# Six spills and 512-byte stack reads for a batch's score stacks, with a new order of all operations

## Chip, cores and metric

One Trainium2 chip, one of its cores. The metric is the time of one execution of the program on the device, in microseconds (us), as the median of its runs.

## What is computed

Eight independent batches go through two blocks. Each begins as a pair of 128 x 256 tiles (channels x tokens), `x` and `ctx`. Cut to what matters:

```python
# block L0: cross-attention, C=128 channels, T=256 tokens, H=16 heads of 8
q  = layer_norm((zt + pos).T);  kv = layer_norm((za + pos).T)
Q, K, V = split(q @ Wq), split(kv @ Wk), split(kv @ Wv)
y  = merge(softmax(Q @ K.T / sqrt(8)) @ V) @ Wo
r  = y + q
x1 = (gelu(layer_norm(r) @ W1 + b1) @ W2 + b2 + r).T
# block L1: RWKV-like, E=256 channels, 128 time steps, 32 heads of 8
xn = ln(x1); sx = shift(xn) - xn
x5 = xn + sx * (maa_stack + tanh((xn + sx*maa_x) @ maa_w1) @ maa_w2)   # five mixes
w  = exp(-exp(time_decay + tanh(x5[1] @ decay_w1) @ decay_w2))
r, k, v, g = x5[3] @ Wr.T, x5[0] @ Wk.T, x5[2] @ Wv.T, silu(x5[4] @ Wg.T)
s[t+1] = k v + w s[t];  out = r . (u*k*v + s)                          # a scan over time
x2 = x1 + group_norm(out) * g @ Wo.T
y  = x2 + sigmoid(xr @ Wr2.T) * (square(relu(xk @ Wk2.T)) @ Wv2.T)      # channel mixing
```

## The kernel before

A batch passes through five stages. **a**: add the position table (`zsum`), layer norm (`centre`, `dev`, `var`, `rstd_a`, `spread`, `nrm`, `affine`), `qk` and `v`. Q and K are split into three bf16 parts (`high`, `middle`, `parts`, by way of `left`), so that six products of bf16 parts stand for one in fp32. **g**: for each of 16 heads the scores as rows of a stack of 62 (48 of them the six products' parts, 8 dims each), of which DVE takes the maximum (`top`, L839); these go back into the stack as two more rows (`guard`). **h**: the scores again, transposed, `probs` (exp on ACT), sums, `wo`, a second layer norm, `ffn1`, `gelu`, `ffn2`, up to `x1`. **r**: the first norm of block L1, `sx1`, `maa1`, `maa2`, `maa3`, the `mix` parts, `mixed`, `vg`, `rk`, the decays, the copies of v (`values`, `v_rep`), `kv` on POOL, `scan` twice on DVE and `rst_low`, `rst_high` (L939), the scan's products with r. **o**: `read`, `heads`, `hrs`, `attn`, `agg`, `o_wo`, `x2`, the second norm, `xkr`, `ff_in`, `kk`, `ff_out`, `y`, `yo`, `store`.

The stages of consecutive batches run interleaved: in a steady cycle a of one batch, g, h, r and o of four earlier ones are in flight. The order is a table. `AT` gives each operation of a stage, for each engine, an offset, and `BEGIN` gives each stage of each batch a start; every engine's program walks the sum of the two in rising order, so an engine issues its instructions strictly in that order and waits on semaphores for the others. The numbers are no times: only the order on each engine has an effect, and an operation that waits holds up all that stands behind it on its engine.

A stack's way: ACT and DVE write `parts` (128 channels x 256, bf16); SP writes them to the DRAM tensor `stacks` (`spill`, L334, twelve transfers a batch: one for each of six rows on the q and on the k side, 64 KB each); when all twelve have landed SP reads q and k stacks back in four transfers (`stack`, L343), each into 48 partitions, a partition being one run of 8 heads x 256 = 4,096 bytes. The weights Wq and Wk are stored with their columns in the order (head parity, dim, head pair), so that this run is contiguous in DRAM. `stack` also waits until the h stage two batches back has read the buffer. `high` of the next batch waits until the spills have landed.

PSUM couples the stages: a and g share the banks `a_even` and `a_odd`, so `top` 0 of batch n waits for `left` and `v_pad` of batch n+1, and `centre` of batch n+2 waits for `guard` of batch n. `top` j waits until DVE is done with `top` j-2. `gelu` needs ACT's gelu table and `probs` the exp table; `to_gelu` (L672) and `to_exp` (L681) load them, 1.3 us each.

Of the kernel before, what the change touches and what calls it, by code (L numbers as in the profile page):

```python
# [46 lines left out]
for _n, _w in WEIGHTS:  # L47
# [7 lines left out]
    "a": (0, 516, 1450, 2311, 3056, 3784, 4503, 5224),  # L55
    "g": (1541, 2452, 3232, 3965, 4632, 5355, 6096, 6856),
    "h": (2395, 3135, 3868, 4576, 5300, 6034, 6762, 7507),
    "r": (3077, 3800, 4519, 5244, 5978, 6692, 7433, 8294),
    "o": (3856, 4576, 5303, 6037, 6752, 7513, 8354, 9406),
# [5 lines left out]
        "SP": {"load": 0, "spill": (530, 598, 956), "stack": 1021},  # L65
        "PE": {"centre": 615, "var": 686, "spread": 756, "qk": 788, "v": 815},
        "ACT": {"dev": 608, "affine": 706, "high": 723, "v_pad": 766, "middle": 1051},
        "POOL": {"zsum": 588, "rstd_a": 1069},
        "DVE": {"var_a": 682, "nrm": 726, "left": 834, "parts": 1072},
    },  # L70
    "g": {
        "SP": {"guard": 12},
        "PE": {"top": (0, 7, 44, 44, 133, 150, 201, 228, 266, 295, 305, 324, 342, 364, 373, 385), "guard": 411},
        "DVE": {"top": (3, 8, 83, 86, 130, 153, 202, 271, 282, 282, 317, 325, 349, 373, 383, 385), "guard": 408},
    },
    "r": {
        "SP": {"values": 0, "v_rep": (0, 117)},
        "PE": {"turn1": 168, "maa1": 263, "maa2": 359, "maa3": 393, "vg": 450, "rk": 531, "decay1": 565, "decay2": 622, "own": 717},
        "ACT": {"xt1": 203, "tanh1": 321, "vt": 440, "gate": 515, "rk": 572, "decay1": 586, "decay2": 623, "own": 749},
        "POOL": {"rstd1": 488, "kv": (982, 999), "rst_low": 1162},  # L80
        "DVE": {"norm1": 109, "xh1": 151, "sx1": 201, "mix": (354, 367, 389), "mixed": 403, "ruk": 667, "gate": 1032, "scan": (685, 755),
            "rst_high": 790},
    },
    "o": {
        "SP": {"store": 908},
        "PE": {"bonus": 23, "read": (34, 71), "turn_read": 81, "turn_att": 329, "o_wo": 382, "turn2": 437, "ff_in": 614, "ff_out": 659},
# [53 lines left out]
def build(nc, x, ctx_in, weights, vecs, pos, first, out):  # L140
    with ExitStack() as stack:
# [173 lines left out]
        def _(sp):  # L315
# [5 lines left out]
            for at in ticks():  # L321
# [7 lines left out]
                for part in range(3):  # L329
                    if a := due(at, "SP", "spill", part):  # L330
                        sp.wait_ge((s_high, s_middle, s_parts)[part], a.n + 1)
                        for side, which in enumerate((Q_ROWS, K_ROWS)):
                            for row in range(PRODUCTS)[which[part]]:
                                sp.dma_start(stacks[a.p, side, :, row], parts[:, part, side, :]).then_inc(s_spilled[a.p], 16)  # L334
# [757 lines left out]
```

## Time and profile before

| | |
|---|---|
| Median of 2 runs | 477.48 us (475.17 and 479.8) |
| The profiled execution's own time | 474.55 us |
| Its span, first to last instruction | 472.8 us |
| PE busy, instructions | 352.9 us, 75%, 2400 |
| DVE busy | 289.8 us, 61%, 623 |
| ACT busy | 215.7 us, 46%, 473 |
| POOL busy | 145.1 us, 31%, 103 |
| Mean granted clock of TensorE | 0.858 of full |
| DMA: packets, MB | 25,969, 29.76 |

The span is what the trace shows; 1.75 us of the execution lie around it. A row of the timeline has the start, the duration, the engine (PE, PEld for its weight loads, DVE, ACT, POOL; SPq is SP's DMA queue), the line of the kernel, what it writes from what, and in brackets how long the engine idled before and what ended that. Nearly everything of one engine runs in order, so a wait named there holds up what follows.

### The profile page before, as it was taken

Reading aid. Unit: us, or ns where it says so; the run is one execution under the profiler, and the core shown is the slowest. Engines: PE = TensorE matmul, PEld = TensorE weight load, DVE = VectorE, ACT = ScalarE, POOL = GpSimd, SP = SyncE. Lnnn points to the kernel's source line nnn. Section 1 sums busy time; section 2 is a strip of 40 time slices with the busy share of each in tenths; the row PEclk is TensorE's granted clock in tenths of the full one; section 3 lists DMA queues with packets and bytes.
Section 4 is the critical chain, followed back from the end, with each engine's and each line's share of the span. In section 5 each row is a group of like instructions: output and inputs, shape, how many; then the busy total and the mean of one; then the engine's idle time right before and its main releaser. Section 6 shows DMA issues by size and latency. Waiting matters only on the chain.

```text
span 472.8 us, 6548 instructions
## 1 busy us (share of the span) xinstructions
PE 352.9 (75%) x2400; PEld 223.1 (47%) x2400; DVE 289.8 (61%) x623; ACT 215.7 (46%) x473; POOL 145.1 (31%) x103
## 2 busy tenths in 40 slices
PE   1556677789988988898888788878987986584224
PEld 0442243545564656456555555564653465363013
DVE  3016437247578957985698479848968635575621
ACT  0231045472286446645764666366446547123010
POOL 7100001101255142515241614064142425507230
PEclk9966559877988998999999999989998799788555
DMA  7335312321431143215221510340040040004000
GB/s 246 140 86 136 69 32 59 68 52 28 101 83 44 44 96 79 53 31 142 61 58 50 142 35 23 101 91 2 12 101 1 1 112 0 1 17 105 1 1 11
DMA packets 25969, 29.76 MB, mean 63 GB/s; under 512 B 4304, under 2 KB 22096, under 8 KB 25808
## 3 DMA queue, kind: packets, MB, share of 16 engines
q1 hardware_dynamic: 25792, 25.86, 22.3%
q10 hardware_dynamic: 144, 3.47, 1.9%
q8 instruction: 19, 0.31, 0.3%
q14 instruction: 14, 0.11, 0.1%
HBM read 20.80 MB, written 8.39 MB: 62 GB/s over the span
## 4 chain that ended last, share of the span: by engine, by line
PE 38%; DVE 27%; issue 13%; ACT 10%; POOL 5%; DMA 2%; SPq 2%; POOLq 0%; ACTq 0%; DVEq 0%
DVE top L839 6%; PE h_sum L473 4%; PE o_bank L388 4%; DVE mixed L904 3%; DVE st L935 3%; PE r_two L528 3%; PE r_one L381 3%; PE a_odd L417 2%; PE r_one L394 2%; PE r_two L381 2%; PE h_even L461 2%; DVE st L939 2%; PE a_even L440 2%; DMA v_rep<-values 2%; PE a_odd L440 1%
## 5 line engine op out<-in xcount | busy, mean ns | idle before, releaser
L839 DVE TENSOR_REDUCE top<-a_even 128x2 f32<-128x512 f32 x64 | 43.9, 687 | 17.8 <-PE a_even L440 8.8
L802 POOL TENSOR_TENSOR hrs<-hvar,mhalf 128x32 f32<-128x32 f32 x8 | 43.6, 5454 | 34.3 <-DVE hvar L958 34.3
L654 ACT ACTIVATE probs<-h_even 128x512 f32<-128x512 f32 x64 | 38.2, 598 | 30.0 <-PE h_even L461 19.6
L839 DVE TENSOR_REDUCE top<-a_odd 128x2 f32<-128x512 f32 x64 | 43.8, 684 | 6.2 <-PE a_odd L440 4.2
L935 DVE TENSOR_TENSOR_SCAN st<-dec_rep,v_rep 128x1024 f32<-128x1024 f32 x16 | 39.8, 2489 | 6.4 <-POOL v_rep L795 5.6
L795 POOL TENSOR_TENSOR v_rep<-v_rep,rk 128x1016 f32<-128x1016 f32 x16 | 39.4, 2464 | 0.0
L654 ACT ACTIVATE probs<-h_odd 128x512 f32<-128x512 f32 x64 | 38.3, 598 | 2.3 <-PE h_odd L461 2.0
L473 PE MATMUL h_sum<-probs,v_pad 128*32 128x256 f32 x512 | 36.6, 408 | 0.1
L440 PE MATMUL a_even<-k_stack,q_stack 62*128 62x256 bf16 x128 | 27.3, 297 | 9.6 <-DVE top L839 6.8
L461 PE MATMUL h_even<-q_stack,k_stack 64*128 64x256 bf16 x128 | 27.4, 298 | 4.5 <-ACT probs L654 4.1
L440 PE MATMUL a_odd<-k_stack,q_stack 62*128 62x256 bf16 x128 | 27.3, 297 | 4.0 <-DVE top L839 4.0
L461 PE MATMUL h_odd<-q_stack,k_stack 64*128 64x256 bf16 x128 | 27.4, 298 | 0.4
L778 POOL TENSOR_TENSOR zsum<-xin,pe_tab 128x512 f32<-128x512 f32 x8 | 10.6, 1319 | 50.0 <-DMA xin<-in_ctx 49.9
L794 POOL COPY v_rep<-initial 128x8 f32<-128x8 f32 x16 | 3.2, 198 | 66.3 <-ACT rk L711 42.2
L799 POOL TENSOR_TENSOR st<-st,rk 128x1024 f32<-128x1024 f32 x8 | 19.0, 2374 | 13.7 <-DVE st L935 13.7
L473 PEld LDWEIGHTS h_sum<-probs,v_pad 128*32 128x32 f32 x512 | 14.0, 113 | 14.1 <-issue 7.0
L787 POOL TENSOR_TENSOR rstd_r<-var_r,mhalf 128x1 f32<-128x1 f32 x8 | 4.4, 552 | 52.7 <-DVE var_r L882 52.7
L805 POOL TENSOR_TENSOR rstd_o<-var_o,mhalf 128x1 f32<-128x1 f32 x8 | 4.4, 553 | 52.5 <-DVE var_o L975 52.5
L904 DVE SCALAR_TENSOR_TENSOR mixed<-r_one,vec,sx 128x128 f32<-128x128 f32 x48 | 13.8, 343 | 10.8 <-PE r_one L394 10.6
L406 PE MATMUL a_even<-zsum,W 128*128 128x512 f32 x16 | 10.5, 746 | 12.2 <-POOL zsum L778 9.7
L440 PEld LDWEIGHTS a_even<-k_stack,q_stack 62*128 62x128 bf16 x128 | 8.5, 97 | 23.3 <-DVE top L839 16.5
L394 PE MATMUL r_one<-th,W 128*128 128x128 f32 x96 | 17.7, 332 | 0.5 <-ACT th L692 0.5
(160 smaller groups left out, 803.3 us busy)
## 6 DMA issues: line engine op xcount, KB each, us to landing
v_rep<-values SPq DMA_DIRECT2D x16, 511.5 KB, 5.4
stacks<-parts SPq DMA_DIRECT2D x96, 64.0 KB, 2.1
W<-in_weights ACTq DMA_DIRECT2D x1, 3392.0 KB, 11.2
q_stack<-stacks SPq DMA_DIRECT2D x16, 192.0 KB, 3.4
k_stack<-stacks SPq DMA_DIRECT2D x16, 192.0 KB, 4.3
xin<-in_x SPq DMA_DIRECT2D x8, 128.0 KB, 2.4
xin<-in_ctx SPq DMA_DIRECT2D x8, 128.0 KB, 2.2
values<-vt SPq DMA_DIRECT2D x8, 128.0 KB, 1.8
```

The source lines that it names most:

```text
L381: mm = pe.matmul(dst[:, m * 128:(m + 1) * 128], w(name, half * E + m * 128, 128), src[:, half, :], start=half == 0, stop=half == 1)
L394: mm = pe.matmul(dst[:, half * 128:(half + 1) * 128], w(f"maa_w2_{group}", half * 128, 128), th[:, group // 4, :], start=True, stop=True)
L440: mm = pe.matmul(a_score[head % 2][:, j * T:(j + 1) * T], q_stack[g.p][e:e + TOP_ROWS, head // 2, j * 128:(j + 1) * 128], k_stack[g.p][e:e ...
L461: mm = pe.matmul(h_score[head % 2][:, j * T:(j + 1) * T], k_stack[h.p][e:e + GUARD_ROWS, head // 2, j * 128:(j + 1) * 128], q_stack[h.p][e ...
L473: mm = pe.matmul(h_sum[quad * QUAD:(quad + 1) * QUAD, half * T:(half + 1) * T], v_pad[h.ring][:, j, HEAD_ORDER[four * 4 + quad], :], probs ...
L654: act.activation(flat(probs[turn % PROBS][:, :, :]), h_score[HEAD_ORDER[turn] % 2][:, :], ACT.Exp, scale=SCORE_SCALE).then_inc(s_probs, 1)
L795: pool.tensor_tensor(kv[:, half, :, 1:NT], v_rep[:, half, :, 1:NT], rk[r.p][:, 1, half, None, 0:NT - 1].broadcast_to([128, S1, NT - 1]), A ...
L799: pool.tensor_tensor(st[:, 0, :, :], st[:, 0, :, :], rk[r.p][:, 0, 0, None, :].broadcast_to([128, S1, NT]), ALU.mult).then_inc(s_rst_low, 1)
L802: pool.tensor_tensor(hrs[:, :], hvar[:, :], mhalf[:, :], ALU.pow).then_inc(s_hrs, 1)
L839: dve.tensor_reduce(top[:, :, head], a_score[head % 2][:, :].rearrange("p (a t) -> p a t", a=2), AX.X, ALU.max).then_inc(s_top, 1)
L904: ins = dve.scalar_tensor_tensor(out=mixed[:, group, half, :], in0=src[:, col:col + 128], scalar=v(f"stack{group}_{half}"), in1=sx[:, half ...
L935: dve.tensor_tensor_scan(flat(st[:, half, :, :]), flat(dec_rep[r.p][:, half, :, :]), flat(kv[:, half, :, :]), 0.0, ALU.mult, ALU.add).then ...
```

## The change

*Fewer transfers.* `stacks` gets the shape (2, 2, C, products, T): for each channel its six rows side by side. One spill then writes a part into all the rows that it belongs to, by reading it with a step of zero: two of three rows, two of two and two of one, six a batch. The waits on `s_spilled` count 6 for 12. The columns of Wq and Wk stay in their natural order, and a stack read picks its channels by a stride: one partition is gathered from 8 runs of 512 bytes.

*A new order.* All of `BEGIN` and `AT` are replaced. On PE a steady cycle keeps its sequence of stages, with these moves: `read` 0 and 1 and `turn_read` of o come ahead of the first tops; `vg` of r comes behind top 7 and ahead of `o_wo`; `rk` stands behind top 13 where it stood behind top 15 and `guard`'s transpose; that transpose now follows `wo`. On DVE: `norm1` directly behind `rst_high`; `xh1` and `heads` ahead of the tops (two tops stood there before in most cycles); six tops, the three mixes, `attn` and `mixed` without anything between; `gate`, `parts`, `agg` and the remaining tops behind `mixed`. On ACT: `decay2` (with `dec_rep`) ahead of `dev` of the a stage; `kk` always ahead of `to_gelu`; `high` behind `to_exp` and `own`. In the last two g stages (g6, g7), three tops ahead of the mixes and thirteen behind `agg`, `guard` behind the first scan. In the first h stage `ffn1`, `gelu` and `ffn2` come ahead of `affine` and `qk` of batch 3. On SP the loads of the next inputs come earlier, `spill` 0 goes ahead of `values`, `spill` 1 behind `v_rep`, and in the ramp `stack` of batch 2 goes ahead of `guard` of batch 1. POOL's sequence in a steady cycle is unchanged.

```diff
 BEGIN = {
-    "a": (0, 516, 1450, 2311, 3056, 3784, 4503, 5224),
-    "g": (1541, 2452, 3232, 3965, 4632, 5355, 6096, 6856),
-    "r": (3077, 3800, 4519, 5244, 5978, 6692, 7433, 8294),
+    "a": (0, 569, 1463, 2444, 3138, 3880, 4609, 5331),
+    "g": (2190, 3227, 4009, 4745, 5483, 6199, 7038, 7766),
+    "r": (3886, 4630, 5358, 6079, 6824, 7550, 8320, 9082),
...
 AT = {
...
-        "ACT": {"xt1": 203, "tanh1": 321, "vt": 440, "gate": 515, "rk": 572, "decay1": 586, "decay2": 623, "own": 749},
+        "ACT": {"xt1": 214, "tanh1": 268, "vt": 335, "gate": 434, "rk": 446, "decay1": 510, "decay2": 558, "own": 729},
...
-        "DVE": {"norm1": 109, "xh1": 151, "sx1": 201, "mix": (354, 367, 389), "mixed": 403, "ruk": 667, "gate": 1032, "scan": (685, 755),
-            "rst_high": 790},
+        "DVE": {"norm1": 0, "xh1": 91, "sx1": 171, "mix": (287, 290, 295), "mixed": 304, "ruk": 609, "gate": 463, "scan": (610, 682),
+            "rst_high": 716},
...
-        stacks = nc.dram_tensor("stacks", (2, 2, 2 * D0, PRODUCTS, H0 // 2, T), BF16, kind="Internal").ap()
+        stacks = nc.dram_tensor("stacks", (2, 2, C, PRODUCTS, T), BF16, kind="Internal").ap()
...
                         for side, which in enumerate((Q_ROWS, K_ROWS)):
-                            for row in range(PRODUCTS)[which[part]]:
-                                sp.dma_start(stacks[a.p, side, :, row], parts[:, part, side, :]).then_inc(s_spilled[a.p], 16)
+                            rows = which[part]
+                            sp.dma_start(stacks[a.p, side, :, rows, :], parts[:, part, side, None, :].broadcast_to([128, len(range(PRODUCTS)[rows]), T])
+                                         ).then_inc(s_spilled[a.p], 16)
...
-                    sp.wait_ge(s_spilled[a.p], dma(a, 12))
+                    sp.wait_ge(s_spilled[a.p], dma(a, 6))
                     for side, dst in enumerate((q_stack, k_stack)):
                         for e in range(2):
                             sp.dma_start(dst[a.p][64 * e:64 * e + SCORE_ROWS, :, :],
-                                         stacks[a.p, side, e * D0:(e + 1) * D0].rearrange("d r i t -> (d r) i t")).then_inc(s_stacked[a.p], 16)
+                                         stacks[a.p, side].rearrange("(i e d) r t -> e (d r) i t", e=2, d=D0)[e]).then_inc(s_stacked[a.p], 16)
...
-                        act.wait_ge(s_spilled[1 - a.p], dma(BATCHES[a.n - 1], 12))
+                        act.wait_ge(s_spilled[1 - a.p], dma(BATCHES[a.n - 1], 6))
...
-    for n in ("Wq", "Wk"):
-        put(n, L0[n].reshape(C, H0 // 2, 2, D0).transpose(0, 2, 3, 1).reshape(C, C))
-    put("Wv", L0["Wv"])
+    for n in ("Wq", "Wk", "Wv"):
+        put(n, L0[n])
```

## Rows read from the trace of the kernel before

**Rows 1.** Busy time by stretch: us; busy (instructions) per engine; PEclk, DMA share, GB/s
```profile
210.00:255.00 45.00, 39.01 (x300) 25.90 (x296) 34.46 (x76) 25.90 (x59) 16.86 (x11) 0.96 0.29 72
```

**Rows 2.** Timeline of DVE, `rst_high` of r0, r2 to r7: start, us, what
```profile
140.78 1.23 DVE L939 TENSOR_TENSOR st<-st,rk 128x1024 f32<-128x1024 f32 x1
...
233.25 1.22 DVE L939 TENSOR_TENSOR st<-st,rk 128x1024 f32<-128x1024 f32 x1
...
278.26 1.22 DVE L939 TENSOR_TENSOR st<-st,rk 128x1024 f32<-128x1024 f32 x1
...
320.74 1.22 DVE L939 TENSOR_TENSOR st<-st,rk 128x1024 f32<-128x1024 f32 x1
...
361.14 1.23 DVE L939 TENSOR_TENSOR st<-st,rk 128x1024 f32<-128x1024 f32 x1
...
401.40 1.22 DVE L939 TENSOR_TENSOR st<-st,rk 128x1024 f32<-128x1024 f32 x1
...
440.15 1.22 DVE L939 TENSOR_TENSOR st<-st,rk 128x1024 f32<-128x1024 f32 x1
```

**Rows 3.** Waits of SP's queue: waiting line, releaser, total us, times, longest
```profile
SPq L354 <- ACT vt L698: 139.3, 8, 37.3
```

**Rows 4.** Timeline of SP, ACT and PE from the first spill on
```profile
24.32 7.70 SPq L334 DMA_DIRECT2D stacks<-parts  x12
...
33.57 0.81 SPq L343 DMA_DIRECT2D q_stack<-stacks  x2
...
36.57 0.60 ACT L631 ACTIVATE parts<-a_even 128x512 bf16<-128x512 f32 x1 [2.16 <-PE a_even L423]
...
37.42 0.57 ACT L639 ACTIVATE v_pad<-a_odd 128x64 f32<-128x64 f32 x4 [0.26 <-PE a_odd L427]
...
39.53 0.28 PE L440 MATMUL a_even<-k_stack,q_stack 62*128 62x256 bf16 x1 [2.14 <-DMA k_stack<-stacks]
```

**Rows 5.** DMA queue, 24.4 to 33.5 us (spills): packets, MB, share of 16 engines
```profile
q1 hardware_dynamic: 1728, 0.79, 33.7%
```

**Rows 6.** The same, 47.4 to 52.9 us (stack reads)
```profile
q1 hardware_dynamic: 256, 0.79, 65.4%
```

**Rows 7.** The page's DMA part, the whole run
```profile
q1 hardware_dynamic: 25792, 25.86, 22.3%
```

**Rows 8.** Timeline of all engines, x1 of h0 and `rk` of r0
```profile
96.37 0.48 DVE L870 SCALAR_TENSOR_TENSOR x<-h_sum,vec,res 128x256 f32<-128x256 f32 x1 [3.21 <-PE h_sum L514]
...
123.93 2.05 PE L381 MATMUL r_two<-mixed,W 128*128 128x128 f32 x16
```

**Rows 9.** The same, the cycle of r3
```profile
239.97 0.18 DVE L958 TENSOR_SCALAR hvar<-hsum 128x32 f32<-128x32 f32 x1
...
250.79 1.54 DVE L913 TENSOR_TENSOR mixed<-mixed,xt 128x640 f32<-128x640 f32 x2
...
259.26 1.95 PE L381 MATMUL r_two<-mixed,W 128*128 128x128 f32 x16
...
266.65 0.79 SPq L343 DMA_DIRECT2D q_stack<-stacks  x2
...
267.28 1.99 ACT L725 ACTIVATE dec_rep<-dec 128x1016 f32<-128x1016 f32 x2
...
269.29 1.28 ACT L672 ACT_TABLE_LOAD   x1
...
271.93 1.10 PE L388 MATMUL o_bank<-W,kk 128*128 128x256 f32 x4 [1.42 <-ACT rr L754]
...
280.23 0.27 PE L440 MATMUL a_even<-k_stack,q_stack 62*128 62x256 bf16 x1 [0.18 <-DVE left L831]
```

**Rows 10.** The page's costliest groups: count | busy, mean ns | idle before
```profile
L839 DVE TENSOR_REDUCE top<-a_even 128x2 f32<-128x512 f32 x64 | 43.9, 687 | 17.8 <-PE a_even L440 8.8
```

**Rows 11.** Timeline of all engines, cycles of r5 and r6
```profile
349.36 0.41 DVE L845 TENSOR_SCALAR guard<-a_even 16x256 bf16<-16x256 f32 x1 [0.48 <-PE a_even L447]
...
394.77 1.28 ACT L672 ACT_TABLE_LOAD   x1
```

## What the rows say of the change

> **What bounds the kernel now.** I read the busy time by stretch first. In one steady batch, 210 to 255 us, PE is busy 39.0 of 45 us and DVE 34.5, and PE's clock is near full [rows 1]. No engine is full, so PE could at best give back some 6 us a batch, and only where an order leaves fewer waits. Next the clock of the pipeline itself: `rst_high`, the last scan product of a batch, starts once a batch, and the distance between two starts is the cost of one cycle [rows 2]. Two cycles from 140.78 to 233.25 take 46.2 each, then come 45.0, 42.5 (no new batch enters), 40.4, 40.3 and 38.8 (no scores left). So 140.8 us are ramp, 299.4 are seven cycles, and 32.6 are the last batch alone.
>
> SP, whose issues the change halves, is no bound in the steady part: it stood 139 us in front of `values` waiting for ACT's `vt` [rows 3]. What is saved on SP's queue there is waited for again at the same place. It can count only where SP's work is on the path, and that is once, in the ramp, before the first scores.
>
> **The ramp: spills and stack of batch 0.** Twelve spills start at 24.32 and hold SP for 7.70 us (0.64 each); the stack reads start at 33.57; the first score matmul follows 5.96 us later, at 39.53 [rows 4]. Afterwards six spills are issued: 6 x 0.64 = 3.9 us, so to 28.2, and with the 1.55 that the last spill took to land before (24.32 + 7.70 to 33.57), 29.7. The bytes and the number of 512-byte pieces written stay at 1,536 a batch (three or two rows go in one transfer), so the bound on the other side is that an issue is priced by its pieces: then 7.7 us again and nothing saved. I take 3.9, since the row prices an issue.
>
> The reads change from 192 pieces of 4,096 bytes a batch to 1,536 of 512. In the spill window the queue had 33.7% of 9.1 us x 16 engines for 1,728 packets, 28 ns each, or 32 if the 1,536 large ones are charged with everything [rows 5]. In the stack window 65.4% of 5.5 x 16 = 57.6 us went into 256 packets, almost all into the 192 of 4,096 bytes: about 290 ns each [rows 6]. So the reads cost 192 x 290 / 16 = 3.5 us of moving now, and 1,536 x 32 / 16 = 3.1 us if a 512-byte read is priced like a 512-byte write. With the queue's mean packet over the whole run, 22.3% of 472.8 x 16 over 25,792 = 65 ns [rows 7], it would be 6.2 us. At the far end, 290 ns whatever the size, it is 27.8 us. I take 32 to 65: same size, other direction. The part of the 5.96 us that isn't moving is 2.5, so the stack would be there at 29.7 + 2.5 + 3.1 = 35.3, or 38.4 at 65 ns.
>
> The row prices eight 512-byte pieces at 256 ns, a little under one of 4,096 at 290. The Trainium skill speaks against this edit: "DMA: Bandwidth & Descriptors", section "Why small descriptors are slow (HBM only)", puts a fixed cost of about 3 cycles on each packet beside one cycle for 32 bytes; as an estimate from that page, eight of 512 bytes take 152 cycles against 131 for one of 4,096, so the reads would take 1.16 x 3.5 = 4.1 us and not 3.1. The first scores would still not wait for them.
>
> They wait for something else, too: `top` of batch 0 also needs `left` and `v_pad` of batch 1, and that `v_pad` ends at 37.42 + 0.57 = 37.99 [rows 4]. So the first matmul moves from 39.53 to 38.0: **-1.5** (bounds: -1.5 and, with 7.7 us of issues and 65 ns, 33.5 + 2.5 + 6.2 = 42.2, +2.7). From there to the first h stage both orders on PE, ACT and DVE agree.
>
> **The ramp: batch 0's h and r.** The new order puts `ffn2` of h0 before `qk` of a3, which now stands ahead of it together with ACT's `affine`, two activations that are each at most the 0.60 of one twice their size [rows 4]; x1 ends at 96.37 + 0.48 = 96.85 [rows 8] and is to come 1 us earlier. Then the mixes of r0 come ahead of later tops as below, on DVE and on PE, and `rk` of r0 starts at 123.93 [rows 8], and is to gain another 1 us. I take **-2.0** (bounds 0, where the tops in front of `rk` take it back, and -3.5).
>
> **A steady cycle** (233.25 to 278.26, [rows 2, 9]). *Middle.* From the end of `heads` (239.97 + 0.18 = 240.15) to the end of `mixed` (250.79 + 1.54 = 252.33) DVE holds eight tops, `gate`, `parts` and `agg` beside `sx1`, the mixes and `attn`. The new order leaves six tops there and puts `gate`, `parts` and `agg` behind `mixed`. A top is 0.69 [rows 10]; `gate` and `agg` are ops of 128x256 like x1's, 0.48 [rows 8], `parts` has a top's size: 2 x 0.69 + 2 x 0.48 + 0.69 = 3.0 leave, of which I count 0.5 as coming back in waiting for `maa2`. `vg`, `values` and the copies of v start some 2.5 us earlier. But `rk`, at 259.26, stands on PE behind all the tops, and in the new order behind top 13. From the end of `mixed` to it are 6.9 us now, with six tops; then there are eight, and `parts` and `agg`: 2 x 0.69 + 0.69 + 0.48 = 2.5 more. What left comes back: **0** at `rk`. *Tail.* In this cycle the table load for gelu (1.28 at 269.29) stands in front of `kk`, and `ff_out` waits for `rr` till 271.93, its last 1.42 idle; `spread`, `nrm`, `y` and the second scan queue behind it. The new order has `kk` ahead of `to_gelu`: up to -1.5. Against that `dev` of the a stage (two activations of 128x512, 0.60 each in [rows 4]) moves behind the 1.99 us of `dec_rep` at 267.28, so that `dec_rep` is 1.2 earlier and a's variance 2.0 later. Following both to `ffn2`, then x1, then `rst_high`, I get -0.9 (bounds -1.5 and +1, if a's chain sets the end). For three such cycles **-2.7**.
>
> **The cycles without a new batch.** In g6 and g7 the new order lays only three of the sixteen tops before the mixes and thirteen behind `agg`: 13 x 0.69 = 9 us. On top come the ops that stand there anyway. `guard` of g7, at 349.36 now [rows 11], comes behind the first scan and ahead of `nrm_h`, some 8 us later, and `nrm_h`, `fn`, `ffn2` and x1 move with it by 1.5 to 2.5. r4, already 42.5 long, **+0.3**; r5, 40.4 now, **+2.2** (bounds -1 and +4 together). In r6 the table load at 394.77 again stands ahead of `kk` [rows 11] and no longer will: **-1.5** (bounds 0 and -2.5). In r7 `gate` goes behind `sx1` and `agg` behind `mixed`, both off the way to `vg`, 0.48 each as above: **-0.9**. The last 32.6 us are one chain and don't change.
>
> **Sum.** -1.5 - 2.0 - 2.7 + 0.3 + 2.2 - 1.5 - 0.9 = -6.1. The profiled execution took 474.55 (span 472.8): 468.4. The two runs shown have a median of 477.48, 2.9 above it. On their scale 471.4; I say 471. Two per cent, about what a measurement of this kernel tells from no change, are 9.5 us: 467.9 and 487.0.
>
> **The rivals.**
> *The cycles gain more.* r1 and r2 take 46.2 now against 45.0 of r3 [rows 2]; if the new order brings all three to 44.1, and r5 keeps its 40.4 because `guard` has room, the sum is -6.1 - 2.4 - 2.2 = -10.7, 466.8, and with the bounds of the ramp (-3.5 for -2.0) 465. For it: DVE has 10 us of waits a cycle [rows 1]. Against it: `rk` behind top 13.
> *The edit is hidden and the orders even out.* Batch 0 gains 1.5 at most, and what is taken from the middle comes back at `rk`: 476 to 479. For it: the zero at `rk` above.
> *Slower: the stack comes late in every cycle.* The reads are issued at 266.65 and needed by the top at 280.23 [rows 9]; the new order has `guard` behind `wo`, and with it the issue some 3 us later, which leaves about 10.5. From 2.5 us + 1,536 pieces / 16 over that, at 83 ns a piece, PE stands still at the first top. At 115 ns, 13.5 us, it is 3 us late in each of seven g stages: 471.4 + 21 = 492; at 290 ns far more. For it: one read of 290 ns. Against it: 512-byte pieces at 28 to 32 ns, and more than twice 32 is needed.
>
> **How the numbers follow.** The forecast 0.38, the edit that is hidden 0.04: together **same 0.42**. The cycles that gain more 0.37: **faster 0.37**. The late stack 0.10, and 0.11 for thirteen late tops, or a late a chain, that cost their upper bounds (+1 and not -0.9 in three cycles, +4 and not +2.5, 0 and not -1.5, +2.7 and not -1.5, 0 and not -2.0: -6.1 + 5.7 + 1.5 + 1.5 + 4.2 + 2.0 = +8.8, 486, and with the scatter of the runs over the line): **slower 0.21**. The range goes down to the first rival's 465 with the lower bounds that it doesn't hold yet (0.6 in three cycles, 1.0 in r6, 1.3 in r4 and r5) and the 2.3 by which the two runs lie off their median: 459, rounded to 458. Up it goes to 485, short of the late stack and of the last case. The likeliest case's own is 465 to 477.
>
> **What would show each step.** 48 issues of spills for 96; some 36,500 packets in the queue's row (1,344 more a batch) with the bytes unchanged; the stack's time to landing at 3 to 7 us. The first top matmul at 38.0, held by batch 1's `v_pad`. `mixed` 9.5 to 10 us after `heads` (12.2 now), but `rk` no earlier in its cycle. Distances of `rst_high` near 44.1 three times, then about 42.8, 42.6, 38.8, 37.9. `kk` ahead of the table load, and no idle 1.4 before `ff_out`. Wrong I am if PE waits for the stack's landing at a first top, if a distance of the first three is over 46, or if the ramp to `rk` of r0 isn't shorter.

## The result, and the profile after

The changed kernel takes **456.28 us** (median of 11 runs, 452.83 to 458.88) where the kernel before takes 475.79 (10 runs, 469.23 to 480.99): ratio **0.964**, 95% interval 0.960 to 0.969. It is faster by 3.6%. The forecast was 471 with a range of 458 to 485; the time lies 1.7 us below the range. The profiled execution has a span of 453.8 us. Of the 15 us below 471, 1.7 are the two runs that the forecast was scaled to (477.48, against 475.79 for ten). Ratios below are against runs of the kernel before on the same chip and come with their interval; they compare only fast runs, those within 1.5% of their kernel's fastest, while the medians are of all runs. Where time went is read from the spans and rows of the profiled executions.

The starts of `rst_high` after, in DVE's timeline, answer to [rows 2]:

```profile
133.45 1.23 DVE L940 TENSOR_TENSOR st<-st,rk 128x1024 f32<-128x1024 f32 x1
...
175.62 1.22 DVE L940 TENSOR_TENSOR st<-st,rk 128x1024 f32<-128x1024 f32 x1
...
217.03 1.22 DVE L940 TENSOR_TENSOR st<-st,rk 128x1024 f32<-128x1024 f32 x1
...
260.20 1.22 DVE L940 TENSOR_TENSOR st<-st,rk 128x1024 f32<-128x1024 f32 x1
...
301.98 1.22 DVE L940 TENSOR_TENSOR st<-st,rk 128x1024 f32<-128x1024 f32 x1
...
343.07 1.22 DVE L940 TENSOR_TENSOR st<-st,rk 128x1024 f32<-128x1024 f32 x1
...
381.95 1.22 DVE L940 TENSOR_TENSOR st<-st,rk 128x1024 f32<-128x1024 f32 x1
...
421.24 1.22 DVE L940 TENSOR_TENSOR st<-st,rk 128x1024 f32<-128x1024 f32 x1
```

Against the forecast, stretch by stretch (us):

| | forecast | before | after | difference |
|---|---|---|---|---|
| up to `rst_high` of r0 | -3.5 | 140.78 | 133.45 | -7.3 |
| cycles of r1, r2, r3 | -2.7 | 137.48 | 126.75 | -10.7 |
| cycles of r4 to r7 | +0.1 | 161.89 | 161.04 | -0.9 |
| last batch | 0 | 32.65 | 32.56 | -0.1 |
| sum | -6.1 | 472.8 | 453.8 | -19.0 |

The missing part lies above all in the three cycles. The next two fences cut a cycle at the same five places: from `rst_high` to the end of `heads`, of `mixed`, to `rk`, to `dec_rep`, to the next `rst_high`. First the cycle of r3 before, then that of r2 after; the granted clock is 1.00 in both throughout (columns as in [rows 1]):

```profile
233.25:240.15 6.90, 5.75 (x63) 2.72 (x63) 6.66 (x18) 5.60 (x16) 0.55 (x1) 1.00 0.22 58
240.15:252.33 12.18, 10.52 (x87) 6.33 (x84) 11.93 (x29) 6.29 (x14) 6.73 (x2) 1.00 0.16 45
252.33:259.26 6.93, 6.58 (x69) 3.95 (x69) 5.59 (x14) 3.21 (x8) 0.55 (x1) 1.00 0.16 51
259.26:267.28 8.02, 6.38 (x42) 4.64 (x40) 3.21 (x10) 3.15 (x9) 4.91 (x4) 1.00 0.58 139
267.28:278.26 10.98, 8.52 (x52) 6.94 (x52) 7.25 (x10) 7.98 (x14) 4.11 (x3) 1.00 0.28 72
```

```profile
175.62:181.49 5.87, 4.90 (x54) 2.77 (x58) 5.56 (x16) 4.92 (x15) 0.55 (x1) 1.00 0.30 92
181.49:191.24 9.75, 8.56 (x84) 5.19 (x76) 9.02 (x23) 5.50 (x13) 6.68 (x2) 1.00 0.01 2
191.24:199.64 8.40, 7.80 (x74) 5.13 (x75) 7.44 (x16) 3.60 (x9) 0.55 (x1) 1.00 0.39 99
199.64:206.12 6.48, 6.14 (x40) 4.16 (x39) 5.05 (x14) 2.98 (x9) 3.76 (x4) 1.00 0.38 95
206.12:217.03 10.91, 9.64 (x59) 7.52 (x57) 7.57 (x12) 9.45 (x18) 5.22 (x4) 1.00 0.47 87
```

The differences are -1.03, -2.43, +1.47, -1.54 and -0.07, together -3.6. So `rk` comes 2.0 earlier after the last `rst_high` (-1.03 - 2.43 + 1.47), where the forecast had zero, and from `rk` on another 1.6 is gained, where it had 0.9.

The pair has full clock, but it is not the same cycle. Each cycle held against itself, `rk` starts 1.97, 2.51 and 0.92 earlier behind the last `rst_high` in r1, r2 and r3, and the way from `rk` to the next `rst_high` is 2.46, 1.95 and 0.92 shorter: -5.4 and -5.3 of the -10.7. The rows for it are `rk` of r1, `rst_high` of r1 and `rk` of r2 before, then `rk` of r1 and r3 after (timelines of PE and DVE):

```profile
167.29 2.05 PE L381 MATMUL r_two<-mixed,W 128*128 128x128 f32 x16
187.38 1.22 DVE L939 TENSOR_TENSOR st<-st,rk 128x1024 f32<-128x1024 f32 x1
213.91 1.95 PE L381 MATMUL r_two<-mixed,W 128*128 128x128 f32 x16
```

```profile
157.99 1.95 PE L382 MATMUL r_two<-mixed,W 128*128 128x128 f32 x16
242.12 1.95 PE L382 MATMUL r_two<-mixed,W 128*128 128x128 f32 x16
```

The tail's rows after answer to [rows 9]:

```profile
199.64 1.95 PE L382 MATMUL r_two<-mixed,W 128*128 128x128 f32 x16
...
206.12 1.99 ACT L726 ACTIVATE dec_rep<-dec 128x1016 f32<-128x1016 f32 x2
...
210.09 1.28 ACT L673 ACT_TABLE_LOAD   x1
...
210.58 1.03 PE L389 MATMUL o_bank<-W,kk 128*128 128x256 f32 x4
...
216.63 0.48 DVE L871 SCALAR_TENSOR_TENSOR x<-h_sum,vec,res 128x256 f32<-128x256 f32 x1 [0.36 <-PE h_sum L515]
```

`kk` is ahead of the load, and `ff_out` has no idle in front of it: that test of the prediction holds.

The transfers' rows after answer to [rows 4, 7, 3]: the timeline of the first spills, stack reads and score matmul, then the page's queue row, then SP's wait for `vt`.

```profile
24.32 3.31 SPq L334 DMA_DIRECT2D stacks<-parts  x6
...
28.92 0.84 SPq L344 DMA_DIRECT2D q_stack<-stacks  x2
...
36.90 0.57 ACT L640 ACTIVATE v_pad<-a_odd 128x64 f32<-128x64 f32 x4 [0.26 <-PE a_odd L428]
...
37.57 0.37 PE L441 MATMUL a_even<-k_stack,q_stack 62*128 62x256 bf16 x1 [0.71 <-ACT v_pad L640]
```

```profile
q1 hardware_dynamic: 35776, 25.86, 23.9%
```

```profile
SPq L355 <- ACT vt L699: 145.5, 8, 25.9
```

An issue takes 0.55 (3.31 / 6) with twice the rows, against 0.64 before, so the spills are priced by the issue. The bytes are the same. The first top stands at 37.57, held by batch 1's `v_pad`. SP still stands 145.5 us in front of `values`. In the stretch of batch 0's stack reads (28.9 to 34) the queue had 80.7% of 5.1 x 16 engines for 1,574 packets, 42 ns each, inside the 32 to 65 of the prediction: 1,536 x 42 / 16 = 4.0 us of moving. The Trainium skill's page "DMA: Bandwidth & Descriptors", section "Why small descriptors are slow (HBM only)", gave 4.1 by the prediction's estimate, and the trace agrees with it better than with the 3.1 that was taken. No matmul waits for it.

### The profile page after: what moved, and what is told of

Read it like the earlier page. It is cut to its first block, busy times and chain, and to the rows that moved or that the text cites. A ratio compares the mean times of both kernels' runs of the same rounds, so it can differ in the third digit from the quotient of the medians.

```text
span 453.8 us, 6500 instructions
## 1 busy us (share of the span) xinstructions
PE 343.2 (76%) x2400; PEld 223.6 (49%) x2400; DVE 290.3 (64%) x623; ACT 216.1 (48%) x473; POOL 142.9 (31%) x103
## 3 DMA queue, kind: packets, MB, share of 16 engines
q1 hardware_dynamic: 35776, 25.86, 23.9%
## 4 chain that ended last, share of the span: by engine, by line
PE 37%; DVE 29%; issue 16%; ACT 11%; POOL 5%; POOLq 0%; ACTq 0%; DVEq 0%
DVE top L840 6%; DVE mixed L905 4%; PE o_bank L389 4%; PE r_one L382 4%; DVE mixed L914 3%; PE r_two L529 2%; PE h_sum L474 2%; PE a_odd L418 2%; PE r_two L382 2%; ACT dec_rep L726 2%; PE o_bank L382 2%; PE a_even L441 2%; PE a_odd L411 1%; DVE st L936 1%; ACT probs L655 1%
## 5 line engine op out<-in xcount | busy, mean ns | idle before, releaser
L936 DVE TENSOR_TENSOR_SCAN st<-dec_rep,v_rep 128x1024 f32<-128x1024 f32 x16 | 38.1, 2383 | 0.6 <-POOL v_rep L795 0.6
L796 POOL TENSOR_TENSOR v_rep<-v_rep,rk 128x1016 f32<-128x1016 f32 x16 | 37.5, 2345 | 0.0
L474 PE MATMUL h_sum<-probs,v_pad 128*32 128x256 f32 x512 | 33.4, 384 | 0.2 <-ACT probs L655 0.2
L462 PE MATMUL h_even<-q_stack,k_stack 64*128 64x256 bf16 x128 | 25.1, 276 | 3.3 <-ACT probs L655 3.0
L782 POOL TENSOR_TENSOR rstd_a<-var_a,mhalf 128x4 f32<-128x4 f32 x8 | 8.1, 1014 | 57.2 <-DVE var_a L826 57.2
L462 PE MATMUL h_odd<-q_stack,k_stack 64*128 64x256 bf16 x128 | 25.0, 275 | 1.1 <-ACT probs L655 0.9
L382 PE MATMUL r_one<-mixed,W 128*128 128x128 f32 x128 | 16.9, 287 | 5.1 <-DVE mixed L914 5.1
L407 PE MATMUL a_even<-zsum,W 128*128 128x512 f32 x16 | 11.5, 807 | 11.5 <-POOL zsum L779 9.7
L788 POOL TENSOR_TENSOR rstd_r<-var_r,mhalf 128x1 f32<-128x1 f32 x8 | 4.4, 552 | 47.4 <-DVE var_r L883 47.4
L382 PEld LDWEIGHTS r_one<-mixed,W 128*128 128x128 f32 x128 | 15.3, 195 | 7.4 <-DVE mixed L914 7.4
L829 DVE TENSOR_TENSOR nrm<-a_odd,dev 128x512 f32<-128x512 f32 x8 | 5.5, 692 | 20.9 <-PE a_odd L418 20.9
```

The lines of the kernel that those rows point to most:

```text
L382: mm = pe.matmul(dst[:, m * 128:(m + 1) * 128], w(name, half * E + m * 128, 128), src[:, half, :], start=half == 0, stop=half == 1)
L462: mm = pe.matmul(h_score[head % 2][:, j * T:(j + 1) * T], k_stack[h.p][e:e + GUARD_ROWS, head // 2, j * 128:(j + 1) * 128], q_stack[h.p][e ...
L474: mm = pe.matmul(h_sum[quad * QUAD:(quad + 1) * QUAD, half * T:(half + 1) * T], v_pad[h.ring][:, j, HEAD_ORDER[four * 4 + quad], :], probs ...
L796: pool.tensor_tensor(kv[:, half, :, 1:NT], v_rep[:, half, :, 1:NT], rk[r.p][:, 1, half, None, 0:NT - 1].broadcast_to([128, S1, NT - 1]), A ...
L936: dve.tensor_tensor_scan(flat(st[:, half, :, :]), flat(dec_rep[r.p][:, half, :, :]), flat(kv[:, half, :, :]), 0.0, ALU.mult, ALU.add).then ...
```

## The experiments

Each kernel is the changed one or the one before with the edit named. Where an order is edited, the diff shows one cycle of one engine. "Three cycles" is the sum of the distances of `rst_high` over r1 to r3 in the run's trace: 137.5 before, 126.75 after.

**Transfers and order apart.** The first kernel has the new places with the old transfers, the second the reverse.

```diff
 first kernel: the changed one, with the spill and stack lines of before
-sp.wait_ge(s_spilled[a.p], dma(a, 6))
+sp.wait_ge(s_spilled[a.p], dma(a, 12))
 second kernel: the one before, with those of the changed one
-sp.wait_ge(s_spilled[a.p], dma(a, 12))
+sp.wait_ge(s_spilled[a.p], dma(a, 6))
```

> The new order of all operations with the old transfers: twelve spills a batch, stack reads of 4,096-byte runs, weights with permuted columns. Theory A (the order makes the gain, the six spills shorten only the first spill window): 456.3 plus the 1.5 us forecast for the ramp, 457.8, ratio to the kernel before about 0.962. Theory B (half of the issues on SP's queue and the smaller pieces make a part in every cycle): 465 or more, ratio 0.977 or more.

> The new transfers alone: six spills and 512-byte reads under the old places and begins. Theory A: 475.8 - 1.5 = 474.3, ratio 0.997, inside the scatter. Theory B: 466 to 468, ratio 0.98. If the stack read in 512-byte pieces were late in the old order, PE would idle for its landing at a first top and the ratio would be over 1.

Order alone: 458.2 us, ratio 0.974 (0.969 to 0.980), three cycles 125.9. Transfers alone: 473.4, ratio 0.996 (0.989 to 1.002), three cycles 138.8. Theory A holds for the cycles: they are as short with the old transfers as with the new ones, so they are the order's. The six spills with their small reads can't be told from no change alone. Beside the new order they give up to 1% by the ratios (0.974, which lies between the two theories, and 0.964); the 1.5 between the two spans (455.3 and 453.8) is inside the changed kernel's own 451.0 to 457.1.

**Ramp and cycles apart.** All engines follow one table up to `rst_high` of r0 and the other behind it.

```diff
 first kernel: new transfers
-up to rst_high of r0 new order, behind it new order
+up to rst_high of r0 old order, behind it new order
 second kernel: new transfers
-up to rst_high of r0 old order, behind it old order
+up to rst_high of r0 new order, behind it old order
```

> New transfers; up to the end of r0 (rst_high of batch 0) every engine follows the old order, behind that the new one. Between the two profiles the start of rst_high of r0 moved from 140.78 to 133.45, 7.3 us. Theory A (the ramp's order makes these 7.3, less what the six spills give): 456.3 + 7.3 - 1.5 = 462. Theory C (the ramp's gain is only a low stretch of the granted clock that fell at another place, 99 to 114 us before and 83 to 94 after): the low stretch falls anywhere, and the time is 456 to 458.

> New transfers; up to the end of r0 every engine follows the new order, behind that the old one. Theory A: 475.8 - 7.3 = 468.5. Theory C: 474 to 476. Were the cycles' gain of 10.7 us in r1 to r3 (46.6, 45.9 and 45.0 to 42.2, 41.4 and 43.2) not the order's but that of an earlier start, this kernel would have short cycles too and come to 457 to 460.

Old ramp: 459.9, ratio 0.977 (0.969 to 0.985), start of `rst_high` of r0 139.3, three cycles 126.5. New ramp: 470.9, ratio 1.002 (0.997 to 1.008), start 136.6, three cycles 137.6. The cycles keep the length of their own order whatever ramp they follow. What the new ramp is worth isn't settled. With the new cycles behind it, it gives 1.3% (0.964 against 0.977). With the old cycles behind it, held against the transfers alone, from which that kernel differs only in the ramp, it gives nothing by the ratios (1.002 against 0.996) and 2.5 us by the medians (470.9 against 473.4). `rst_high` of r0 starts at 134.1 (transfers alone) and 139.3 with the old ramp and the new transfers, and anywhere from 133.3 to 136.7 in the 13 traces with the new ramp and the new transfers. So the 7.3 between the two first traces holds several us of scatter, and the forecast's 3.5 is neither shown nor refuted. Theory C isn't refuted either: both medians lie between its time and theory A's, and the stretch of low clock (granted 0.54 from 99 to 114 before, 0.53 from 83 to 94 after) was not held fixed.

**One part of a cycle undone**, each in r1, r2 and r3 of the changed kernel. In r2's cycle:

```diff
 front (DVE)
-rst_high norm1 left xh1 heads top0 top1 sx1
+rst_high left norm1 top0 top1 xh1 heads top2 top3 sx1
 middle (DVE)
-top5 mix0 mix1 mix2 attn mixed agg top6 parts top7 top8 x2 top9
+top5 top6 parts mix0 attn mix1 top7 mix2 agg top8 top9 mixed x2
 rk (PE)
-top13 turn2 turn_sums rk turn_ctx top14 top15 decay1 wo guard
+top13 top14 top15 turn2 turn_sums guard rk turn_ctx decay1 wo
 tail (PE)
-guard h_centre decay2 centre h_var ff_in var
+guard centre h_centre decay2 h_var var ff_in
 load (ACT)
-kk to_gelu
+to_gelu kk
```

> The changed kernel with one undoing in the cycles of r1, r2 and r3: on DVE two tops again ahead of xh1 and heads and two more ahead of sx1, norm1 behind left; on PE the same tops ahead of read 1 and turn_read. Theory P (each stretch of the cycle gives what the two profiles show for it): from rst_high to the end of heads the clean cycles take 6.90 before and 5.87 after, so +1.0 in each of three cycles, 456.3 + 3.0 = 459.3, distances of rst_high near 43.1, 42.4, 43.9. The prediction's working, which counted nothing for this move: 456.3, distances as in the changed kernel (42.2, 41.4, 43.2).

> The changed kernel with the middle of the cycles r1, r2 and r3 undone: on DVE ten tops, parts and agg again ahead of mixed, on PE tops 8 and 9 and o_wo again ahead of vg. Theory P: heads to mixed 12.18 before and 9.75 after, mixed to rk 6.93 and 8.51, so the undoing costs 2.43 - 1.58 = 0.85 a cycle: 456.3 + 2.6 = 458.9. The prediction's working (0 at rk, all comes back): 456.3, distances unchanged, mixed 2.4 later behind heads and rk no later in its cycle.

> The changed kernel with rk of r1, r2 and r3 put back behind top 15 and guard's transpose on PE, and tops 14, 15 and guard ahead of xkr on DVE. Theory P: from rk to dec_rep 8.02 before and 6.37 after, and rk itself later by two tops (2 x 0.69): +1.4 to +2.5 a cycle, 460.5 to 463.8, distances near 44. Rival (PE is the bound and has the same work wherever rk stands, and guard and the stack come earlier again): 456 to 457.5, distances as in the changed kernel.

> The changed kernel with the tail of the cycles r1, r2 and r3 undone: ACT's dev of the a stage ahead of decay2, to_gelu ahead of kk, high ahead of to_exp; PE's centre ahead of decay2 and var ahead of ff_in; DVE's var_a ahead of ruk. The prediction's working: 0.9 a cycle, 456.3 + 2.7 = 459.0. Theory P: from rk to rst_high 19.00 before and 17.28 after, 1.7 a cycle, less what rk's place makes of it: 457 to 461.4. Rival (the tail was never late, x1 and the second scan end it whichever comes first): 456 to 457.

> The changed kernel with the gelu table load of r1, r2 and r3's cycles ahead of kk again, and nothing else. The prediction's working (this was the gain of the tail): +1.4 a cycle, 456.3 + 4.2 = 460.5. Theory L (the load delays ff_out and y, which stand ahead of the second scan on DVE, but x1 comes a little earlier; the tail's gain is dec_rep ahead of dev): at most +0.5 a cycle, 456.3 to 457.8.

| undone | us | ratio (interval) | three cycles | more than 126.75 |
|---|---|---|---|---|
| front | 462.9 | 0.982 (0.976 to 0.989) | 131.3 | 4.6 |
| middle | 472.2 | 1.002 (0.998 to 1.006) | 142.5 | 15.8 |
| `rk` | 461.5 | 0.980 (0.974 to 0.986) | 129.9 | 3.2 |
| tail, with `dev`, `high`, `var_a` and the load | 467.0 | 0.991 (0.987 to 0.996) | 135.3 | 8.5 |
| the load alone | 460.8 | 0.971 (0.964 to 0.977) | 131.5 | 4.8 |

No part is free to undo, which speaks against the zeros of the forecast. The load alone costs 1.0 in r1 (43.21 for 42.17) and 1.4 in r3 (44.56 for 43.17), where the granted clocks are the same (1.00 and 0.96), near the 1.4 that the prediction read from `ff_out`'s idle; in r2 it costs 2.3 with a granted clock of 0.96 for 1.00. Theory L's "at most 0.5" falls, though the whole time isn't clear of the changed kernel's (0.971 and 0.964, with intervals that meet). But the parts sum to far more than the 10.7 between the kernels, so undoing one doesn't measure its gain. Some of the column is clock as well: PE's granted clock over the three cycles is 1.00, 1.00, 0.96 in the changed kernel, 0.93, 1.00, 0.96 with the middle undone, and 1.00 throughout with `rk` undone. The undone middle shows why the sum is too large: it isn't the old middle, but an order like it on DVE and in part on PE, in a new surrounding. PE and DVE then wait for each other in turn (timeline of PE and DVE, cycle of r2):

```profile
200.76 0.71 PE L395 MATMUL r_one<-th,W 128*128 128x128 f32 x4 [2.20 <-DVE mixed L905]
...
203.15 0.69 DVE L840 TENSOR_REDUCE top<-a_odd 128x2 f32<-128x512 f32 x1 [1.08 <-PE a_odd L441]
...
207.66 0.60 PE L382 MATMUL r_one<-mixed,W 128*128 128x128 f32 x3 [1.21 <-DVE mixed L914]
```

`mixed` starts there 19.98 behind the last `rst_high` (14.07 in the changed kernel) and `rk` 28.30 (24.02): of 5.9 lost, 1.6 is made good up to `rk`, the rest arrives at the next `rst_high` (45.68 against 41.41).

**Half a cycle undone.** So I took whole halves: up to `rk` old and from `rk` on new, and the opposite.

```diff
 first kernel, PE, DVE and ACT in the cycles of r1, r2 and r3
-rst_high to rk: new order
+rst_high to rk: old order
 second kernel
-rk to rst_high: new order
+rk to rst_high: old order
```

> The changed kernel, but in the cycles of r1, r2 and r3 PE, DVE and ACT follow the old order from rst_high to rk, and the new one from rk to the next rst_high. The prediction's working (what leaves the middle comes back ahead of rk, 0 a cycle): 456.3, distances as in the changed kernel (42.2, 41.4, 43.2). Theory L (the way from one rst_high through the mixes, rk, dec_rep and the scans to the next is one closed chain, and only what DVE can do in its idle time comes back): rst_high to rk 26.01 before and 24.13 after, 1.9 a cycle, so 456.3 + 5.7 = 462.0, distances near 44.

> The opposite half: in the cycles of r1, r2 and r3 the new order up to rk, and from rk to the next rst_high the old order on PE, DVE and ACT (tops 14 and 15 and guard, which the old order has ahead of rk, stay where the new one has them). The prediction's working: 0.9 a cycle, 456.3 + 2.7 = 459.0. Theory L: rk to rst_high 19.00 before and 17.28 after, 1.7 a cycle, 461.4; as the undone tail with the table load ahead of kk cost 8.5 in three cycles, up to 465.

464.1 us, ratio 0.980 (0.972 to 0.988), and 468.9, ratio 0.992 (0.988 to 0.995). The three cycles, with the two kernels in the corners:

| | old tail | new tail |
|---|---|---|
| old up to `rk` | 137.5 | 134.4 |
| new up to `rk` | 141.4 | 126.75 |

With the new tail the new first half is worth 7.7, 2.6 a cycle, at the same granted clock (1.00, 1.00, 0.96). With the old tail it gains nothing. That it costs 3.9 isn't shown: 3.4 of it fall in r1 (49.99 for 46.60), and that trace has more low clock (0.93, 0.89, 0.96) than the one before (0.93, 0.96, 1.00). The halves belong together. In the case of the old tail PE's `centre` of the a stage stands in front of `h_centre` and `decay2`, and waits for `guard`, which the new first half leaves behind `rk`. ACT then idles 4.25, and `rk` to `dec_rep` takes 9.41 for 6.48 (timeline of that kernel, cycle of r2):

```profile
214.46 0.41 DVE L848 SCALAR_TENSOR_TENSOR guard<-a_even,guard 16x256 bf16<-16x256 f32 x1
...
215.02 1.10 PE L407 MATMUL a_even<-zsum,W 128*128 128x512 f32 x2 [1.04 <-DVE guard L848]
...
216.58 0.38 ACT L664 ACTIVATE devsq_h<-h_odd 128x256 f32<-128x256 f32 x1 [4.25 <-PE h_odd L496]
```

**The coupling, step by step.** To that kernel I first gave the new place of `centre` and `dev` alone, then also that of `var` and `var_a`.

```diff
 first kernel, PE and ACT
-centre h_centre decay2
+h_centre decay2 centre
-dev decay2
+decay2 dev
 second kernel, the same and on PE and DVE
-var ff_in
+ff_in var
-var_a ruk scan0
+ruk scan0 var_a
```

> The kernel with the new order up to rk and the old tail in the cycles of r1, r2 and r3, with one thing of the new tail put back: PE's centre and ACT's dev of the a stage come behind decay2 instead of ahead. Coupling theory (rk ahead of guard is a gain only if centre, which waits for guard, doesn't stand ahead of decay2; in the cycle of r2 with the whole old tail centre started at 215.02 after 1.04 of waiting for guard, and rk to dec_rep took 9.4 instead of 6.4): 3 us a cycle come back, 459 to 461, distances near 43. Rival (the old tail is slow for its table load and its scan behind yo): 465 or more.

> The kernel with the new order up to rk and, in the tails of r1, r2 and r3, centre and dev behind decay2, and now also two more moves of the new tail: PE's var behind ff_in, DVE's var_a behind the first scan. All else of the tail is old (second scan behind yo, in r1 behind x1, in r3 the table load ahead of kk). In the run with centre alone moved, PE stood 2.31 us at var for dev, ff_in, kk and the first scan behind it, and the three cycles took 52.4, 48.8 and 48.5. Theory V (the late variance of the a stage was priced rightly as a loss, and the new order escapes it because nothing stands behind var and var_a that the loop needs): most of it comes back, distances 43 to 45, sum 129 to 133, 458 to 462. Rival (the loss lies in what is still old): sum over 137, 466 or more.

The first made it worse: 480.6 us, ratio 1.020 (1.009 to 1.030), three cycles 149.6. So the coupling theory, as I put it, fell. `rk` to `dec_rep` did shorten, to 7.44, but the a stage came late, and all else in the old tail's order waits behind it:

```profile
224.23 1.65 PE L411 MATMUL a_odd<-W,devsq 128*128 128x1 f32 x8 [2.31 <-ACT dev L621]
...
225.92 0.16 DVE L826 TENSOR_SCALAR var_a<-a_odd 128x4 f32<-128x4 f32 x1 [3.80 <-PE a_odd L411]
...
226.53 2.28 DVE L936 TENSOR_TENSOR_SCAN st<-dec_rep,v_rep 128x1024 f32<-128x1024 f32 x1
...
229.54 0.38 ACT L751 ACTIVATE kk<-o_bank 128x256 f32<-128x256 f32 x1 [5.36 <-PE o_bank L389]
```

The second took 12.8 of this away: 464.8 us, ratio 0.980 (0.970 to 0.990), three cycles 136.8, a hair under the rival's bound and above theory V's 129 to 133. Not all of the 12.8 need be the two moves: the granted clock is 0.93, 0.86, 0.93 in the first kernel's cycles and 1.00, 0.92, 0.96 in the second's, some 28 and 11 us at half speed. At the 1.1 to 1.5 that 3.5 us of it cost in r3 (see below), an estimate is that 5 to 7 are clock. The two moves carry the rest of the coupling that was found. The 10 that remain lie in what was still old (the second scan behind `yo`, in r1 behind x1; the load in r3; `decay1`) and in the clock, and weren't taken apart.

**The cycles without a new batch.**

```diff
 all engines
-behind rst_high of r3: new order
+behind rst_high of r3: old order
```

> The changed kernel up to the end of r3, behind that the old order of all engines (cycles of r4 to r7 and the last batch). The prediction's working for these cycles (+0.3, +2.2, -1.5, -0.9: +0.1 in all): 456.2, and r5 about 2 us shorter than in the changed kernel. From the distances of r4 to r7 in the runs with the old order throughout (161.9, 163.8 and 164.4 in sum) and with the new one (160 to 161): 459, all four cycles alike or longer, r5 not shorter.

459.5 us, ratio 0.974 (0.966 to 0.982); r4 to r7 take 42.88, 41.08, 38.46 and 40.57, 163.0 in sum, against 161.0. Four traces have the old order in these cycles (161.9, 163.8, 164.4 and 163.0, mean 163.3) and 13 the new one (159.7 to 161.9, mean 160.5): it is worth some 2.8, or 0.9 between the first two traces. r5 is as long with three early tops (41.09) as with the old order. The thirteen late tops cost nothing, since `nrm_h` waits for `h_spread` and not for `guard` (timeline after, cycle of r5):

```profile
335.55 0.41 DVE L848 SCALAR_TENSOR_TENSOR guard<-a_even,guard 16x256 bf16<-16x256 f32 x1
...
336.08 0.61 PE L505 MATMUL h_odd<-W,rstd_h 128*128 128x128 f32 x4
...
336.72 0.42 DVE L866 TENSOR_TENSOR nrm_h<-h_odd,dev_h 128x256 f32<-128x256 f32 x1 [0.76 <-PE h_odd L505]
```

**A shorter tail, and what it gives.** In the tail's rows after, x1 waits for `ffn2`, which goes back to `fn` behind the table load.

```diff
 PE
-ff_in var h_spread ff_out spread ffn1 own qk ffn2
+ff_in h_spread var ff_out ffn1 spread own ffn2 qk
 ACT
-to_gelu fn affine gelu to_exp
+fn to_gelu gelu affine to_exp
 DVE
-nrm_h nrm y scan1
+nrm_h scan1 nrm y
```

> A version that goes on where theory L points: in the cycles of r0 to r6 PE's h_spread ahead of var, ffn1 ahead of spread, ffn2 ahead of qk; ACT's fn ahead of the gelu table load, gelu ahead of affine; DVE's second scan directly behind nrm_h. In the changed kernel's cycle of r2 h_spread starts at 210.05 although rstd_h ends at 208.01, fn waits for the load until 211.50, and x1 at 216.63 for ffn2. Theory L: up to 2.0 a cycle in r1 to r3 and 1.1 in r4 to r6, 456.3 - 9.3 = 447. Rival (the a stage, now later, or PE as a whole sets the cycle): 455 to 458.

> The changed kernel itself once more, beside the version that follows, for the comparison of the two and for a second trace: 455 to 458, distances of rst_high within 1.5 of 42.2, 41.4, 43.2, 41.8, 41.1, 38.9, 39.3.

> The version with the shorter tail, and in the cycles of r0 to r3 besides: ACT's to_exp and own ahead of affine, v_pad behind read; PE's qk behind the first two scores, v behind turn_read. In the shorter tail's trace dec_rep to rst_high fell from 10.91 to 9.55, but rst_high to the end of heads rose from 5.9 to 7.1 and 7.7, DVE waiting 1.74 for turn_read. If that wait comes from qk, v and to_exp in front of read and turn_read, 1.0 to 1.5 a cycle is kept: 450 to 452, r1 to r3 near 41. Rival (PE has 37.5 of 41.3 us of work in such a cycle and gives nothing more; the a stage, later still, holds the first tops): 454 to 458.

The shorter tail: 454.3 us, ratio 0.956 (0.951 to 0.961), span 452.1. The changed kernel once more: 454.7, ratio 0.963 (0.957 to 0.970), span 453.6. The third (besides, `to_exp` and `own` ahead of `affine`, `qk` and `v` further back): 455.3, ratio 0.966 (0.959 to 0.972), span 452.0. The intervals overlap: neither is shown to beat the changed kernel. In r1 to r3 the three take 126.2, 126.7 and 126.1, so the rivals came nearer than the gains. At the end of the shorter tail's r2 `dec_rep` to `rst_high` fell from 10.91 to 9.55, and the next stretch, the front of r3, rose from 6.44 (217.03 to 223.47 in the changed kernel) to 7.69, with DVE waiting for PE in it (busy times by stretch, then a row of DVE's timeline):

```profile
208.68:218.23 9.55, 8.87 (x53) 7.04 (x52) 7.89 (x11) 8.19 (x15) 6.47 (x4) 1.00 0.48 100
218.23:225.92 7.69, 6.79 (x62) 3.38 (x64) 5.71 (x16) 6.41 (x17) 0.55 (x1) 1.00 0.23 69
```

```profile
223.00 0.42 DVE L945 TENSOR_TENSOR att<-vtok,o_bank 128x256 f32<-128x256 f32 x1 [1.74 <-PE o_bank L585]
```

So 1.36 were saved and 1.25 taken back. PE is busy 8.87 of 9.55 and 6.79 of 7.69 there, 37.5 of the 41.3 of the whole cycle of r2, which fits PE's work as the bound; no run shows it, as none has less work on PE. The third kernel took `qk` and `v` from in front of `read` and `turn_read` and gained nothing, so these two were not what held the front. Only r4 and r5, without an a stage, became shorter (40.30 and 39.75 for 41.78 and 41.09).

## Why the prediction was wrong

*What held.* 48 spill issues; the packets (35,776 for "some 36,500") at unchanged bytes; the stack landing in 3.5 and 4.7 us; the first top held by `v_pad`, 2.0 earlier than before for the 1.5 forecast; `mixed` 9.75 behind `heads` ("9.5 to 10"); `kk` ahead of the load; the last batch. Whether the ramp's -3.5 and the -1.5 in it reach the end of the run, the runs don't settle.

*Where it failed: "What left comes back: 0 at `rk`."* `mixed` came 2.43 earlier behind `heads`, as forecast (2.5). But what comes back behind `mixed` was counted one for one, 2.5; it was 0.45, 1.38 and 1.97 in r1, r2 and r3. The busy rows fit this: DVE's work there rose by 1.85 (5.59 to 7.44), and a part of it went into time that DVE had idled (5.59 of 6.93 busy before). And the step's list begins at the end of `heads`: that `norm1`, `xh1` and `heads` stand ahead of the tops was told in the change and not costed, and measured +0.31, -1.44 and -0.46. Together -1.97, -2.51 and -0.92, -1.8 a cycle on average and not 0. The undone first half confirms it with 2.6 a cycle.

*The tail* was put at -0.9, bounds -1.5 and +1, and measured -2.46, -1.95 and -0.92, -1.8 on average. The reason given, `kk` ahead of the load, has its price (1.0 to 1.4 in the run), but in r1 and r2 `kk` stood ahead already: `rr` ran at 180.86 and 226.18, the load at 181.25 and 226.56 (timeline of ACT before, cycle of r2):

```profile
226.18 0.36 ACT L754 ACTIVATE rr<-o_bank 128x256 f32<-128x256 f32 x1
226.56 1.28 ACT L672 ACT_TABLE_LOAD   x1
```

It could count in r3 alone. Most of the gain came from `dec_rep`, 2.27, 1.07 and 1.12 earlier behind `rk`. The prediction set against it a loss of 2.0 for a late variance of the a stage. The run with `centre` alone moved paid such a loss. But the new order has `var` behind `ff_in` and `var_a` behind the first scan, so neither of these waits for the variance any more. I had not followed these two moves. `nrm`, which needs the variance, still stands in front of the second scan (timeline of DVE, cycle of r2, before and after):

```profile
228.94 0.69 DVE L828 TENSOR_TENSOR nrm<-a_odd,dev 128x512 f32<-128x512 f32 x1 [2.36 <-PE a_odd L417]
```

```profile
212.72 0.69 DVE L829 TENSOR_TENSOR nrm<-a_odd,dev 128x512 f32<-128x512 f32 x1 [1.52 <-PE a_odd L418]
```

It starts 6.60, 6.60 and 7.72 behind `dec_rep` in r1, r2 and r3, against 7.39, 7.48 and 6.68 before: 0.8 and 0.9 sooner and 1.0 later, where the loss was put at 2.0.

*The drain* was put at +0.1 and measured -0.9 between the two first traces, -2.8 between the means of all. By the means "r4 +0.3" was -1.8, "r5 +2.2" was -0.3, "r6 -1.5" was -1.3 and "r7 -0.9" was +0.7, so two terms fell the one way and one the other. In r5 `guard` moved as foreseen, but `nrm_h` waited for something else; r4 and r7 weren't followed up.

*One cause behind these.* The cycle is a loop: `rst_high`, `norm1`, the mixes, `rk`, `dec_rep`, the scans, and on DVE x1 with the next `rst_high`. I priced each move by what stands next to it and let the gains cancel; on a loop a gain stays unless some engine is full, and none was [rows 1]. That reading fits the runs, but none of them tests the loop by itself, and two of the expectations drawn from it missed (the load alone, the shorter tail). The rival "the cycles gain more" (0.37) had the direction, with 465 to 467 at best.

*What stays open.* Part of the 10.7 is clock. PE was at the lower level of its clock, 1.2 GHz, in three stretches of r1 to r3 before (granted 0.66 over 150 to 155, 0.57 over 178 to 182 and over 222 to 226) and in one after (0.66 over 253 to 258). The new order's r3 takes 43.17, 43.10 and 43.51 in the runs with such a stretch and 42.05 twice without: 1.1 to 1.5. The sums of the three cycles differ less, 126.75, 126.67 and 126.49 against 125.90 and 125.98. So, as an estimate, two fewer stretches are worth 1 to 3 of the 10.7. The order's part stays: with full clock r3 takes 45.01 before and 42.05 in the new order, 3.0 less. What makes the clock fall there was not tried.

## What to carry to other kernels

In a software pipeline find the loop that closes from one batch to the next, and follow each moved instruction along it to the end of the cycle before letting two moves cancel; count as coming back only what the receiving stretch can't take into its idle time. Moves of an order belong together: half of a good order can gain nothing over none of it, so undoing one part measures its fit and not its gain, and a square of old and new halves tells more. When a loop's saved time reappears in the next stretch with an engine 90% busy, as in two orders here, suspect that engine's work as the bound before trying a third. And hold the granted clock of two cycles together before comparing their lengths.

## What was not expected of the hardware

The stretches of low clock don't belong to the order alone. In two traces of the changed kernel they lie in the same places (28 to 67, 83 to 94, 124 to 131, 253 to 258 us) and differ only late in the drain. But its 12 executions have mean granted clocks from 0.852 to 0.916, and of the 11 other traces that share its transfers and its order up to `rst_high` of r0, eight have full clock from 28 to 66. Nor do the stretches always cost: in two of these eight, with the front and with the load undone, `rst_high` of r0 still starts at 133.71 and 133.72, no earlier than the 133.45 with 0.51 over 28 to 66, so PE's speed there isn't what the ramp waits for. And a 512-byte read into a stack, 42 ns a packet, brought the 4,096 bytes of a partition in 336 ns where one large packet took about 290: eight times the packets at 1.2 times the moving.
